# Expert weights' transfers that wait for the last score group in place of the last key unit

**Trace summary.** The page is one execution under the profiler, slowest core; times in us unless marked ns, Lnnn a source line. Parts: engine busy times, 40 slices in busy tenths (PEclk is TensorE's granted clock), DMA queues, the critical chain, the costliest instruction groups (busy, mean ns, idle before and its releaser), DMA issues.

```text
span 275.8 us, 6263 instructions; the slowest of 8 cores (270.5 to 275.8 us)
## 1 busy us (share of the span) xinstructions
PE 244.7 (89%) x2633; PEld 191.2 (69%) x2633; DVE 165.1 (60%) x330; ACT 120.7 (44%) x206; POOL 66.1 (24%) x56
## 2 busy tenths in 40 slices
PE   0899899999989998979999877959999999989994
PEld 0876687889978545756555757849989888755551
DVE  4888999977830468651126379684984055464332
ACT  1384434545985676360414236143647332261110
POOL 1015738547152100000850004333270000000000
PEclk9999999999999999999999998889999999999999
DMA  6996689996262995038059700299960199100000
GB/s 149 230 346 198 162 245 254 264 265 195 83 210 93 292 314 217 8 147 302 5 170 279 267 2 2 82 321 317 318 267 0 51 308 387 59 0 2 0 2 10
DMA packets 9772, 47.05 MB, mean 171 GB/s; under 512 B 1552, under 2 KB 1936, under 8 KB 6800
## 3 DMA queue, kind: packets, MB, share of 16 engines
q1 hardware_dynamic: 9744, 46.65, 54.3%
HBM read 42.39 MB, written 0.07 MB: 154 GB/s over the span
## 4 chain that ended last, share of the span: by engine, by line
PE 70%; DVE 15%; issue 5%; DMA 4%; ACT 3%; SPq 1%; DVEq 0%; ACTq 0%
PE psA L1081 5%; PE psA L114 4%; DMA rows<-in_rows 4%; PE psB L107 3%; PE psF L74 3%; PE psE L1596 3%; PE psE L92 3%; PE psF L75 3%; PE psF L76 3%; PE psA L74 3%; DVE workspace L1160 2%; PE psA L76 2%; PE psA L75 2%; PE psE L83 2%; PE psA L1582 2%
## 5 line engine op out<-in xcount | busy, mean ns | idle before, releaser
L260 POOL TENSOR_TENSOR pl<-workspace,ph 128x1152 fp32r<-128x1152 f32 x6 | 15.9, 2661 | 46.2 <-ACT ph L254 46.2
L74 PE MATMUL psF<-ctx_hi,ph 128*128 128x258 f32 x68 | 21.1, 311 | 3.2 <-issue 1.9
L76 PE MATMUL psF<-ctx_hi,pl 128*128 128x258 f32 x68 | 19.8, 291 | 0.0
L75 PE MATMUL psF<-ctx_lo,ph 128*128 128x258 f32 x68 | 19.8, 291 | 0.0
L74 PEld LDWEIGHTS psF<-ctx_hi,ph 128*128 128x128 f32 x68 | 13.4, 197 | 3.8 <-issue 2.1
L247 ACT ACTIVATE turned<-turned 128x1024 f32<-128x1024 f32 x8 | 8.5, 1059 | 13.1 <-DVE turned L501 13.1
L75 PEld LDWEIGHTS psF<-ctx_lo,ph 128*128 128x128 f32 x68 | 13.5, 198 | 0.0
L490 DVE TENSOR_TENSOR workspace<-psA,workspace 128x1024 f32<-128x1024 f32 x10 | 11.9, 1218 | 2.7 <-PE psA L76 2.6
L1185 DVE TENSOR_REDUCE workspace<-workspace 128x128 f32<-128x1152 f32 x6 | 13.4, 2246 | 0.1
L76 PEld LDWEIGHTS psF<-ctx_hi,pl 128*128 128x128 f32 x68 | 13.4, 197 | 0.0
L1017 POOL TENSOR_TENSOR slot_b<-slot_b,workspace 128x2048 f32<-128x2048 f32 x1 | 4.6, 4599 | 36.7 <-DMA slot_b<-in_f_w 36.7
(11 more groups left out here) (447 smaller groups left out, 675.2 us busy)
## 6 DMA issues: line engine op xcount, KB each, us to landing
workspace<-workspace SPq DMA_DIRECT2D x32, 128.0 KB, 4.2
turned_e<-in_e SPq DMA_DIRECT2D x3, 768.0 KB, 9.3
probs_e<-in_e SPq DMA_DIRECT2D x3, 768.0 KB, 10.0
rows_e<-in_e SPq DMA_DIRECT2D x3, 768.0 KB, 13.0
slot_b<-in_f_w SPq DMA_DIRECT2D x2, 1024.0 KB, 7.2
probs_h<-in_f_h SPq DMA_DIRECT2D x2, 1024.0 KB, 8.0
rows_h<-in_f_h SPq DMA_DIRECT2D x2, 1024.0 KB, 14.9
weights_e<-in_e SPq DMA_DIRECT2D x2, 768.0 KB, 13.2
```

Of the source, the lines that this page charges most:

```text
L74: pe.matmul(out, lh, rh, start=start, stop=False)
L75: pe.matmul(out, lh, rl, start=False, stop=False)
L76: return pe.matmul(out, ll, rh, start=False, stop=stop)
L260: engine.tensor_tensor(w.pl[e % 2][:, 0:w.tiles, :], pr, w.ph[e % 2][:, 0:w.tiles, :].bitcast(F32), ALU.subtract).then_inc(w.rested, 1)
```

**Starting point.**

| | us |
|---|---|
| time, median of 3 runs (lowest to highest) | 279.37 (277.82 to 279.45) |
| profiled execution, its own time | 277.59 |
| its span on the slowest core (core 0) | 275.8 |
| spans of the 8 cores | 270.5 to 275.8 |
| busy on core 0: TensorE matmul | 244.7 (89%) |
| VectorE, ScalarE, GpSimd | 165.1, 120.7, 66.1 |
| weights' queue, share of 16 DMA engines | 54.3% |

**Task.**

```python
# 4: cross-attention of the 64 normed rows over 1024 context rows and themselves, 16 heads of 64
kv = concat([layer_norm(ctx), layer_norm(lat)]) @ Wkv;  k, v = split_heads(kv);  q = split_heads(layer_norm(lat) @ Wq) * scale
x = x + layer_norm(softmax(where(mask, q @ k.T, -max)) @ v @ Wout)
# 5: causal self-attention over the 64 rows, 8 heads of 128, one shared key and value head
x = x + attention(layernorm(x)) @ Wo
# 6: experts: 32 routed (8 chosen for each row) and a shared one
g, u = einsum('th,eih->eti', y, expert_gate), einsum('th,eih->eti', y, expert_up)
outs = einsum('eti,ehi->eth', silu(g) * u, expert_down)          # all 32 are computed
x = x + (gathered top 8 of outs * topk_w).sum(1) + mlp(y, shared_gate, shared_up, shared_down)
```

**Modification.** The first entry of the experts' weights waits for `scored(3)`, the count of `c1.scored` at which the last chunk's last group is scored, in place of `made`, at which the last of the 16 key units is made. Entries behind it keep their own conditions and their order.

```diff
-        (*e1(0), "turned_e0", made), (*e1(1), "turned_e1", made), (*e1(2), "turned_e2", made), (*e1(3), "weights_e0", made),
+        (*e1(0), "turned_e0", scored(3)), (*e1(1), "turned_e1", made), (*e1(2), "turned_e2", made), (*e1(3), "weights_e0", made),
         (*e1(4), "weights_e1", made), ("a1_wo", i.a1_wo, "c", (k.q1.projected, 2)), (*e1(5), "turned", (k.c1.latents_turned, 1)),
         (*e1(6), "h", scored(0)), (*e1(7), "e", scored(1)), (*e1(8), "f", scored(2)), (*e1(9), "raw", scored(3)),
         (*e1(10), "probs_e0", read1), (*e1(11), "probs_e1", read1), (*e1(12), "probs_e2", read1), (*e1(13), "rows_e0", read1),
```

**Estimate beforehand.** The prediction took the second cross-attention to be bound by TensorE and VectorE's score work in turn, with no expert weight waited for. Removing the stall with the slow clock behind it gave 279.4 - 2.1 = 277.3 us, range 275.2 to 280.2.

**Effect.** Run time went down by 1.3%.

| | before, us | after, us |
|---|---|---|
| median | 279.40 | 276.0 |
| ratio, 95% interval | | 0.9867 (0.982 to 0.9914) |
| profiled execution, its own time | 277.59 | 275.52 |
| its span on the slowest core | 275.8 (core 0) | 273.7 (core 6) |
| spans of the 8 cores | 270.5 to 275.8 | 270.3 to 273.7 |

The medians lie 3.4 us apart. By the ratio the kernel is 1.3% faster, with an interval of 0.9% to 1.8%, or 2.4 to 5.0 us.

What follows compares the result with a forecast made beforehand.

Steps and rivals of the forecast that it cites:

- TensorE's unexplained wait of 1.9 us inside the burst: Second cross-attention, core 0: one matmul with its data ready waited 1.9 us, taken for instructions arriving late behind the transfers.
- The prediction's sum: First expert transfer to store: core 0's 98.3 us less core 1's 96.2 us, 2.1 us to be gained.
- the clock: Core 0, inside the burst: granted clock of 0.75 for 5 us after the stall, counted within the 2.1 us.
- The transfers were forecast to end by 243 us: Last seven couples of expert weights: in by about 243 us, or 248 with gaps, the last wanted after 260.
- The way to the other side: End of cross-attention, self-attention and router under full queues: two 1.9 us stalls replace one, 281.5 us; over 1% slower: 0.10.

**Why the prediction was right, and where its sum was too small.**

The main cause of the gain: in the kernel before, a block of TensorE's own instructions came late behind the burst of expert weights, and five of eight cores lost 0.5 to 2.9 us by it in one stage of the second cross-attention; with the burst held back none does. The prediction named this mechanism, and its 277.3 us lies 1.3 us above the measured 276.0; but it held a change within 1% the likeliest (0.60), and the measured one is 1.3%, to which it had given 0.30.

- The prediction said that TensorE's unexplained wait of 1.9 us inside the burst was late instructions. That held. The trace shows the 16 KB packet with the instructions starting 4.1 to 5.7 us after the stage's dense scores began, against 1.0 to 1.6 us without the burst. On the three cores where it was in by 5.3 us there was no stall, and on the five where it came in at 6.0 to 6.9 us TensorE stalled for 0.8 to 1.9 us. Two runs settle it. When matmuls added at the start of the program shifted it by half a block and the burst was left alone, the stall left its place and came back one chunk later, 1.4 to 3.9 us on every core; when the burst was then held back too, it was gone on all eight, and the span fell from 289.1 to 284.6 us.
- The Trainium skill, page "Runtime: NRT & Kernel Launch", section "Instruction fetch mechanics", says that an engine's instructions come in blocks of 16 KiB, or 256 instructions, by a DMA queue of the engine's own, and that crossing a block's end is mostly hidden. The size agrees (21 packets with 0.34 MB); the hiding fails here under a full burst, where 64 recorded matmuls pass in 1.1 us, by 0.8 to 1.9 us.
- The prediction's sum was 2.1 us, from comparing the slowest core with one that had no stall over the stretch from the first expert transfer to the store. This is the term that was mis-sized. The slow core had lost its clock (0.66 in the 5 us ahead of the burst) and so issued its burst later against its own scores: 1.2 us ahead of them, where the other core had 2.0 us. The difference hid 0.8 us of the loss. The heads are scored in four chunks; measured from the third chunk's first score matmul to the fourth's, the slowest core lost 15.12 - 12.19 = 2.93 us, and the change gave back 2.94.
- Two cores stalled and kept the full clock; they lost 0.3 us less than their stall, 0.5 of 0.8 and 1.0 of 1.3. By that measure about 1.6 of the slowest core's 2.9 us are the stall, and about 1.3 the clock. Three cores had a mean granted clock of 0.70, 0.66 and 0.75 over 5 us from about the end of stalls of 1.0, 1.7 and 1.9 us, and lost 2.1, 2.8 and 2.9 us. The prediction had the clock in its account, but not its size.
- The measured 3.4 us (2.4 to 5.0 by the interval) is more than 2.9; the rest isn't settled. In the two traced executions the slowest cores differ by only 2.1 us, as the scores began 0.9 us later on the changed kernel's. What makes a core late ahead of this stage, a start of the scores up to 2.5 us (before) or 3.3 us (after) behind the earliest core's and a fall of the clock, occurs in both kernels. In two untraced executions of the kernel before (279.65 and 279.01 us) single cores had a mean granted clock of 0.979; in its traced one (277.59 us) none was under 0.988, and in the changed kernel's executions of 274 to 276 us none was under 0.993. So the median execution of the kernel before may have lost more to the clock than the traced one, which no trace here shows.
- The transfers were forecast to end by 243 us, or 248 with gaps, and to be waited for by nobody. After the change they ended at 242.6 us on the slowest core and between 238 and 243 us on all. From the first score of the last chunk to the store the cores took 81.9 to 82.1 us before and 81.9 to 82.0 after, so nobody waited for them.
- The way to the other side, two stalls in the later stages under the moved transfers, didn't occur: TensorE's matmuls there are some 8 in a microsecond, against 64 in 1.1 us in the scores. That this density is the reason is argued, not shown.
- That the load itself slows the engines, a rival that the prediction left out, was tried by starting the burst 12 us earlier, one chunk of scores ahead but still behind the packet that had come late: with a DMA share of 0.82 over 13 us no stage took longer, and the kernel took 274.5 us against 274.2. A later packet of instructions started 3 to 5 us late there, and as it wasn't wanted soon, nothing was lost.

**What to carry to other kernels.**

A wait for "issue" in the middle of a run of matmuls whose data are ready, inside a long burst of transfers, can be a late block of instructions: look for the instruction queue's packet in a narrow window of the DMA view, and compare its start with that of the same packet on a core or in a kernel without the burst. Here a prefetch with slack did best when it started behind the packet that the densest run of small instructions asks for; how long it then overlapped with compute cost nothing. In these runs a late block cost time only where it was wanted soon, as in the run of matmuls that follows dense scores. An edit that adds or removes instructions ahead of such a place can move the stall, as 96 added matmuls did, so a small gain or loss of such an edit may have nothing to do with what it was made for.

**What the runs showed of the hardware.**

- A transfer of 16 KB on a queue of its own started 4.1 to 5.7 us after the first score matmul of the stage that stalled, against 1.0 to 1.6 us without the burst, so 3.0 to 4.6 us late. On core 0 nine large transfers had been issued on another queue by then, at a DMA share of 0.95. The Trainium skill, page "DMA: Bandwidth & Descriptors", section "Queues, rings and completion order", says that each DMA engine takes the queues in turn, packet by packet; by that alone one would expect a much shorter delay than these 3 us or more, and the runs don't show where in the path it arises.
- VectorE, ScalarE and GpSimd were busy for the same time in this stage (the 12.2 us from the third chunk's first score matmul to the fourth's) with the DMA share at 0.88 and at 0.01: 10.59, 5.50 and 5.34 us against 10.53, 5.50 and 5.33. Windows of the kernel before with shifted instructions (core 0) and of the kernel after (core 6):

```profile
188.00:200.20 12.20, 10.76 (x211) 9.80 (x210) 10.59 (x12) 5.50 (x6) 5.34 (x2) 1.00 0.88 265
```

```profile
177.20:189.40 12.20, 10.75 (x207) 9.78 (x206) 10.53 (x11) 5.50 (x6) 5.33 (x2) 1.00 0.01 3
```

- 96 fp32 matmuls of 64x64 at the start of the kernel, recorded as 192, took 20.7 us, 108 ns for each recorded one, while the same shape runs at 17 ns for each recorded one in the scores (64 in 1.1 us), where the four quarters of the array take turns. All those at the start used one quarter of the array, one bank and the same weights; which of these costs the time wasn't tried.
